# Four graph layers on 8 cores: the first rows loaded in halves, layer 0 normalised without its deviation, GpSimd's 512-wide steps in two, and all orders, owners and banks new

### What does this kernel compute?

```python
h = relu((x - mean) / sqrt(var + 1e-5))                       # ahead of each layer
# layer 0
q, k = split(h @ W_qk.T); v = h @ W_v.T                       # q, k: 64 wide
w = softmax(sum((q @ k.T) / 8 * adj, axis=-1), axis=nodes)    # one weight for each node
x = x + w * v
# layer 1: attention of 8 heads, scores times 2 * adj, softmax, context, projection
# layer 2
x = x + (adj @ (h @ W + b)) / adj.sum(-1)
# layer 3
e = leaky_relu(sj[None, :] + si[:, None] + ab); alpha = adj * exp(e); T = alpha / alpha.sum(-1)
x = x + relu(h @ Wk0 + (T @ h) @ Wk1 + (T @ T @ h) @ Wk2 + biases)
```

### Which lines change?

The first graph's rows are loaded as two halves with a semaphore each, and the statistics of the first half start when it is there. All loads get new places in SyncE's order: both halves of x first, then the q/k weights, layer 0's value weights, and then the first adjacency tile (before: q/k weights, x, adjacency, value weights). In layer 0 the normalised tile is relu(x - mean), made without the deviation; the deviation, a positive factor of each row, is multiplied in where q and k leave PSUM (`qk0`) and into the softmax weight (`w_prob`). On GpSimd the 512-wide subtractions and products are issued as two of 256 (`by_half`). `DUE`, `OWNER`, `FIRST_BANK` and `IDLE` are new throughout, and both banks of `hid_mm` are told apart in what frees them.

```diff
--- before.py
+++ after.py
@@ -26,80 +26,82 @@
 
 
 DUE = {
-    "load_wqk": (0,), "load_x": (50, 530, 690, 1273), "load_adj": (210, 769, 1115, 2431),
-    "stats0": (353, 833, 993, 1576), "load_w": (370, 927, 848, 1036, 1352, 1194, 2589, 2948, 2510),
-    "moments0": (431, 959, 1071, 1721), "rstd0": (464, 992, 1104, 1765), "adj_turn": (525, 1084, 1449, 2759),
-    "norm0": (579, 1212, 1277, 1981), "adj_t": (630, 1203, 1570, 2865), "turn0": (668, 1300, 1406, 2253),
-    "split_hi": (673, 1252, 1151, 1358, 1687, 2440, 2914, 3251, 2813), "adj_hi": (693, 1304, 1634, 3014),
-    "split_lo": (735, 2170, 1511, 1638, 2110, 2491, 3868, 3994, 3668), "xt0_hi": (773, 1410, 1522, 2383),
-    "adj_lo": (826, 1387, 2297, 3242), "v0_mm": (850, 1491, 1806, 2613), "xt0_lo": (899, 1473, 1850, 2811),
...
+    "load_x": (0, 4, 5, 10), "load_wqk": (1,), "load_w": (2, 9, 8, 12, 14, 16, 18, 19, 20),
+    "load_adj": (3, 6, 11, 13), "load_bqk": (7,), "load_rows": (15,), "load_edge": (17,),
+    "stats0": (383, 776, 842, 1204), "moments0": (461, 909, 925, 1424), "norm0": (489, 941, 1060, 1451),
+    "rstd0": (494, 1168, 966, 1751), "split_hi": (554, 1108, 1006, 1382, 1589, 1928, 2237, 2494, 2441),
+    "turn0": (573, 1116, 1181, 1892), "split_lo": (621, 1263, 1072, 1587, 1690, 2054, 2369, 3197, 3038),
+    "adj_turn": (625, 946, 1461, 1957), "xt0_hi": (637, 1180, 1244, 1956), "adj_t": (689, 1059, 1540, 2021),
+    "xt0_lo": (716, 1271, 1330, 2185), "v0_mm": (735, 1250, 1505, 2091), "adj_hi": (752, 1132, 1642, 2135),
+    "adj_lo": (823, 1406, 1846, 2512), "v0_ml": (875, 1391, 1821, 2307), "qk0": (967, 1500, 1912, 2424),
...
 OWNER = {
-    "norm0": "VVGV", "adj_t": "SSSS", "split_hi": "VSSSSVSSS", "adj_hi": "SSSS", "split_lo": "VGGGVGGGV",
-    "adj_lo": "GGGG", "qk0": "SVSS", "norm1": "VVGG", "q1": "SVSS", "k1": "SVVV", "v1": "SVVS", "x1_bias": "VVGG",
-    "pt": "SSSSSSVSVVSSVSSSVVVSVSVVSSSSSSVS", "s_wide": "GGGV", "r": "VSSV", "c_hi": "SSSS", "c_lo": "VGGG",
-    "x2_bias": "GGGG", "norm2": "GVVG", "norm3": "GVGG", "alpha": "VGVV", "alpha_hi": "SVSS", "xw1": "VVSS",
-    "alpha_lo": "VGGV", "y1_hi": "SVSV", "xw0": "SSSS", "y1_lo": "GGGV", "xw0_bias": "VVVG",
+    "split_hi": "VSSSSVSSS", "split_lo": "VGVGVVGGG", "adj_t": "SSSS", "adj_hi": "SVSS", "adj_lo": "GGGG",
+    "norm0": "VVGV", "qk0": "SSSV", "x1_bias": "GGGV", "norm1": "GVSS", "q1": "SSSS", "k1": "SSSV", "v1": "SSVV",
+    "pt": "SVSVSVVSSVVSSSVSVSSVSSVVSSSSSSSS", "s_wide": "GVVG", "r": "VSSS", "c_hi": "VVSV", "c_lo": "VGGV",
+    "x2_bias": "GGGG", "norm2": "GGGV", "norm3": "VVVG", "alpha": "VGGV", "alpha_hi": "SVVS", "alpha_lo": "GVVV",
+    "xw1": "SSSS", "y1_hi": "SSSS", "y1_lo": "VVVG", "xw0": "SSSS", "xw0_bias": "GGVV",
 }
 
 
 FIRST_BANK = {
...
 }
...
@@ -111,7 +113,7 @@
 }
 WIDE = ("v0_mm", "xw2_mm", "y1_mm", "hid_mm")
 ON_TENSOR = ("adj_turn", "turn0", "v0_mm", "v0_ml", "near_mm")
-IDLE = (20, 2, 5)
+IDLE = (20, 3, 3)
 
 
 EACH = {"edge_dots": 3, "masked": HEADS, "neg": HEADS, "exp": HEADS, "heads_turn": HEADS, "pt": HEADS, "scores": 2, "context": 2,
@@ -141,8 +143,8 @@
         return []
     freed = FREED_BY[step]
     first = FIRST_BANK[step][g if step == "context" else place(step, g, part)]
-    at = part if freed == "pt" else 1 if freed == "hid" else 0
-    return [(first + n, freed, g, at) for n in range(2 if step in WIDE else 1)]
+    return [(first + n, freed, g, part if freed == "pt" else n if freed == "hid" else 0)
+            for n in range(2 if step in WIDE else 1)]
 
 
 def uses_before(plan):
@@ -235,6 +237,7 @@
         work = ctx.enter_context(nc.psum_tensor("work", [P, BANKS, BANK], F32))
 
         s_x = [sem(f"s_x_in{g}") for g in range(G)]
+        s_x_rest = sem("s_x_rest_in0")
         s_adj = [sem(f"s_adj_in{g}") for g in range(G)]
         s_weights = [sem(f"s_weight_in{n}") for n in range(len(W_NAMES))]
         s_bias_in, s_bias_rows, s_edge_rows = sem("s_bias_in"), sem("s_bias_rows"), sem("s_edge_rows")
@@ -324,7 +327,10 @@
                 return ap.rearrange("(o n) -> o n", o=1).broadcast_to([P, ap.shape[0]])
 
             for _, step, g, h in PLAN:
-                if step == "load_x":
+                if step == "load_x" and g == 0:
+                    sp.dma_start(x_even[:, 0, 0], x[0, 0:P, :]).then_inc(s_x[0], 16)
+                    sp.dma_start(x_even[:, 0, 1], x[0, P:N, :]).then_inc(s_x_rest, 16)
+                elif step == "load_x":
                     sp.dma_start(x_even[:, g], x[g].rearrange("(t p) d -> p t d", p=P)).then_inc(s_x[g], 16)
                 if step == "load_adj":
                     sp.dma_start(adj_n[:, g], adj[g].rearrange("(t p) d -> p t d", p=P)).then_inc(s_adj[g], 16)
@@ -365,6 +371,11 @@
                     last = nc.gpsimd.tensor_tensor(dst[:, r, :], src[:, r, :], row[:, :], ALU.add)
                 last.then_inc(done_at, 1)
 
+            def by_half(dst, a, b, op, done_at):
+                for r in range(NT):
+                    last = nc.gpsimd.tensor_tensor(dst[:, r, :], a[:, r, :], b[:, r, :], op)
+                last.then_inc(done_at, 1)
+
             made = [0]
 
             def then(ins):
@@ -378,8 +389,7 @@
                 if step == "split_lo":
                     hl = w_hl[W_NAMES[g]]
                     pool.wait_ge(*done("split_hi", g))
-                    nc.gpsimd.tensor_tensor(hl[:, 1, :, 0:D], early[g], hl[:, 0, :, 0:D].bitcast(F32), ALU.subtract)\
-                        .then_inc(signal(step, g), 1)
+                    by_half(hl[:, 1, :, 0:D], early[g], hl[:, 0, :, 0:D].bitcast(F32), ALU.subtract, signal(step, g))
                 if step == "bksum":
                     pool.wait_ge(s_edge_rows, 16 * (4 + HOPS))
                     then(nc.gpsimd.tensor_tensor(bk_row[:, :], edge_rows[:, 1], edge_rows[:, 2], ALU.add))
@@ -391,8 +401,8 @@
                 for n in range(4):
                     if step == f"rstd{n}":
                         pool.wait_ge(*done(f"moments{n}", g))
-                        owner = owned(f"norm{n}", g)
-                        if owner in "GS":
+                        owner = owned(f"norm{n}", g) if n > 0 else ""
+                        if owner in ("G", "S"):
                             nc.gpsimd.tensor_scalar(mean_neg[:, g, n], moments[:, g, n, :, 0], -1.0, 0.0, ALU.mult, ALU.add)
                         then(nc.gpsimd.tensor_scalar(var_eps[:, g, n], moments[:, g, n, :, 1], 1.0, EPS, ALU.mult, ALU.add))
                         last = nc.gpsimd.tensor_tensor(rstd[:, g, n], var_eps[:, g, n], half[:, :], ALU.pow)
@@ -400,7 +410,13 @@
                             then(last)
                             last = nc.gpsimd.tensor_tensor(mean_rstd[:, g, n], mean_neg[:, g, n], rstd[:, g, n], ALU.mult)
                         last.then_inc(signal(step, g), 1)
-                    if step == f"norm{n}":
+                    if step == "norm0" and n == 0:
+                        pool.wait_ge(*done("moments0", g))
+                        for r in range(NT):
+                            last = nc.gpsimd.tensor_scalar(x_norm(g)[:, r, :], x_in(0, g)[:, r, :], moments[:, g, 0, r, 0:1],
+                                                           0.0, ALU.subtract, ALU.max)
+                        last.then_inc(signal(step, g), 1)
+                    elif step == f"norm{n}":
                         pool.wait_ge(*done(f"rstd{n}", g))
                         for r in range(NT):
                             last = nc.gpsimd.tensor_scalar(x_norm(g)[:, r, :], x_in(n, g)[:, r, :], mean_neg[:, g, n, r:r + 1],
@@ -421,23 +437,21 @@
                                             1.0, 0.0, ALU.mult, ALU.add).then_inc(signal(step, g), 1)
                 if step == "c_lo":
                     pool.wait_ge(*done("c_hi", g))
-                    nc.gpsimd.tensor_tensor(left_hl[:, g, 1, :, 0:N], spare[:, g, 1], left_hl[:, g, 0, :, 0:N].bitcast(F32),
-                                            ALU.subtract).then_inc(signal(step, g), 1)
+                    by_half(left_hl[:, g, 1, :, 0:N], spare[:, g, 1], left_hl[:, g, 0, :, 0:N].bitcast(F32), ALU.subtract,
+                            signal(step, g))
                 if step == "adj_lo":
                     pool.wait_ge(*done("adj_hi", g))
-                    nc.gpsimd.tensor_tensor(adj_hl[:, g, 1], adj_t[:, g], adj_hl[:, g, 0].bitcast(F32), ALU.subtract)\
-                        .then_inc(signal(step, g), 1)
+                    by_half(adj_hl[:, g, 1], adj_t[:, g], adj_hl[:, g, 0].bitcast(F32), ALU.subtract, signal(step, g))
                 if step == "alpha":
                     pool.wait_ge(*done("e_exp", g))
-                    nc.gpsimd.tensor_tensor(spare[:, g, 0], spare[:, g, 1], adj_t[:, g], ALU.mult).then_inc(signal(step, g), 1)
+                    by_half(spare[:, g, 0], spare[:, g, 1], adj_t[:, g], ALU.mult, signal(step, g))
                 if step == "alpha_lo":
                     pool.wait_ge(*done("alpha_hi", g))
```

(84 more changed lines are left out.)

### Where does the old version spend its time?

How to read it: one execution, slowest core, us unless ns; L and a number is a source line. 1 busy time by engine, 2 the same in 40 slices (tenths; PEclk the granted TensorE clock), 3 DMA queues, 4 the chain that set the end, 5 groups by cost and what they waited for, 6 DMA issues and landing times.

```text
span 143.4 us, 3352 instructions; the slowest of 8 cores (139.4 to 143.4 us)
## 1 busy us (share of the span) xinstructions
PE 130.1 (91%) x1120; PEld 116.7 (81%) x1120; DVE 122.8 (86%) x413; ACT 88.3 (62%) x243; POOL 69.4 (48%) x133
## 2 busy tenths in 40 slices
PE   5839999799993999999999999999999999987980
PEld 5729998698892688698768897998799999987980
DVE  1298399999999698999999999979779768999894
ACT  3130971486991497998899989694461715655410
POOL 2234789176792029310386461774037967621350
PEclk9996899999999599999999999999999999999997
DMA  3999999300000000000000000000000000011104
GB/s 96 245 313 282 195 238 199 86 0 0 7 0 0 0 0 7 2 5 0 0 0 5 2 2 5 0 0 0 5 0 0 5 0 0 2 37 58 57 0 146
DMA packets 7500, 7.16 MB, mean 50 GB/s; under 512 B 694, under 2 KB 7356, under 8 KB 7484
## 3 DMA queue, kind: packets, MB, share of 16 engines
q1 hardware_dynamic: 7484, 6.95, 17.9%
HBM read 5.90 MB, written 1.05 MB: 48 GB/s over the span
## 4 chain that ended last, share of the span: by engine, by line
PE 56%; DVE 29%; DMA 4%; issue 4%; ACT 3%; SPq 1%; POOL 1%; DVEq 0%; ACTq 0%
PE work L861 31%; PE work L847 12%; PE work L950 6%; PE work L965 6%; DMA heads<-in_L_gnn_W_v 4%; DVE spare L834 2%; DVE rows L564 2%; DVE x_even L839 2%; DVE spare L660 2%; DVE x_even L564 2%; DVE spare L598 2%; DVE stats L650 2%; DVE xt_hl L665 2%; DVE x_odd L598 2%; DVE heads L729 1%
## 5 line engine op out<-in xcount | busy, mean ns | idle before, releaser
L499 ACT ACTIVATE heads<-heads,s_neg 128x256 f32<-128x256 f32 x64 | 31.6, 500 | 0.3 <-POOL s_neg L389 0.3
L729 DVE CUSTOM_DVE_ANT_0 heads<-work,adj_n 128x256 f32<-128x256 f32 x64 | 23.3, 414 | 1.6 <-PE work L950 1.6
L847 PE MATMUL work<-ident,heads 128*128 128x128 f32 x128 | 18.4, 275 | 2.1 <-DVE k_cols L713 2.1
L861 PE MATMUL work<-w_h,xt_hl 128*128 128x256 f32 (+1 forms) x144 | 19.8, 283 | 0.4 <-DVE xt_hl L665 0.4
L861 PE MATMUL work<-w_v,xt_hl 128*128 128x384 f32 (+1 forms) x96 | 17.9, 331 | 2.0 <-DVE w_v L626 1.8
L861 PEld LDWEIGHTS work<-w_h,xt_hl 128*128 128x128 f32 x144 | 18.0, 189 | 1.0 <-DVE xt_hl L665 1.0
L847 PEld LDWEIGHTS work<-ident,heads 128*128 128x128 f32 x128 | 14.4, 140 | 4.1 <-DVE k_cols L713 2.3
L861 PEld LDWEIGHTS work<-w_v,xt_hl 128*128 128x128 f32 x96 | 14.8, 195 | 3.1 <-DVE w_v L626 2.1
L389 POOL TENSOR_SCALAR s_neg<-s_top 128x2 f32<-128x2 f32 x32 | 6.1, 195 | 21.7 <-DVE s_top L729 21.6
L861 PE MATMUL work<-left_hl,adj_hl 128*128 128x258 f32 (+1 forms) x96 | 13.8, 288 | 0.8 <-DVE left_hl L803 0.8
L509 ACT ACTIVATE heads<-work 128x512 f32<-128x512 f32 x21 | 11.9, 590 | 2.0 <-PE work L847 1.9
(11 more groups left out here) (142 smaller groups left out, 304.1 us busy)
## 6 DMA issues: line engine op xcount, KB each, us to landing
x_even<-in_x SPq DMA_DIRECT2D x4, 256.0 KB, 6.6
adj_n<-in_adj SPq DMA_DIRECT2D x4, 256.0 KB, 6.7
heads<-in_L_gnn_Wk SPq DMA_DIRECT2D x4, 256.0 KB, 8.0
out_x<-x_even SPq DMA_DIRECT2D x8, 128.0 KB, 1.7
edge_rows<-in_L_gnn_bk SPq DMA_DIRECT2D x3, 128.0 KB, 7.4
heads<-in_L_gnn_W_v SPq DMA_DIRECT2D x1, 256.0 KB, 5.9
heads<-in_L_gnn_Wq SPq DMA_DIRECT2D x1, 256.0 KB, 8.0
heads<-in_L_gnn_Wv SPq DMA_DIRECT2D x1, 256.0 KB, 6.3
```

Of the source, the lines that this page charges most:

```text
L499: last = nc.scalar.activation(row_slot(g, h)[:, at], row_slot(g, h)[:, at], ACT.Exp, bias=s_neg[:, g, h, r:r + 1], accum_out=s_sum[:, g, r ...
L729: last = nc.vector.tensor_tensor_reduce(row_slot(g, h)[:, r * N:(r + 1) * N], scores_ps(g, h)[:, r * N:(r + 1) * N], adj_n[:, g, r, :], SC ...
L847: last = nc.tensor.transpose(dst[:, k * 256 + r * P:k * 256 + (r + 1) * P], src(r, k), ident[:, :])
L861: last = nc.tensor.matmul(dst[:, r], lhs(p, k, r), rhs(q, k, r), start=begins, stop=ends)
```

### How long did it take before?

| what | value |
|---|---|
| time, median of 3 runs | 144.12 us (143.65 to 144.70) |
| span of the profiled execution, slowest core (core 2) | 143.4 us; its own time is not on the page, only this span |
| spans of the 8 cores | 139.4 to 143.4 us, mean granted clock 0.971 to 0.999 |
| TensorE busy | 130.1 us (91%) |
| VectorE, ScalarE, GpSimd busy | 122.8, 88.3, 69.4 us |
| 0 to 10 us | TensorE busy 6.30, VectorE 4.08 us, loads at 211 GB/s |
| 24 to 40 us | TensorE busy 15.02, VectorE 15.76 us |
| 44 to 60 us | TensorE busy 14.04, VectorE 14.29 us, granted clock 0.89 |
| 60 to 118 us | TensorE busy throughout |
| 118 to 130 us | TensorE busy 11.39, VectorE 11.20 of 12 us |
| 130 to 143.4 us | TensorE busy 8.89, VectorE 10.61 us, granted clock 0.94 |

### What did the forecast say?

TensorE was taken to bound the middle, 60 to 118 us, leaving gains before it and in the last 20 us: 144.1 - 1.5 - 0.7 - 0.3 = 141.6 us, range 139.7 to 144.2.

### What happened to the run time?

The edit cost 1.1% of the run time.

| | before | changed |
|---|---|---|
| time, median of 5 runs | 144.19 us (143.65 to 144.70) | 145.96 us (145.26 to 148.31) |
| ratio to the kernel before | 1 | 1.0114 (95% interval 1.0077 to 1.0151) |
| ends of the 8 cores in the profiled execution | 139.4 to 143.4 us | 137.3 to 146.4 us |
| TensorE busy, slowest core | 130.1 us | 130.4 us |

The change made the kernel 1.1% slower.

What follows compares the result with a forecast made beforehand.

Steps and rivals of the forecast that it cites:

- Start: Before layer 0's first product: value weights sooner, about 1.1 us, and their split ahead of GpSimd's adjacency step, about 1.0; sum 2.1 us.
- The first term: At the start: layer 0's value weights load ahead of the first adjacency tile, 256 KB less in front, about 1.1 us.
- the second term: At the start: the value weights' split comes ahead of GpSimd's adjacency step, which had slowed their cast; about 1.0 us more.
- 1.5 us of it reaches the stretch from 16 to 45 us: Of the start's 2.1 us, 1.5 reach this stretch, since VectorE sets it and its work hardly shrinks.
- Tail: Near the end: VectorE steps wait for half a GpSimd step, about 0.5 us less; two such collisions give 0.7 us.
- Orders and owners cancel: Turns of order and owner: VectorE gains as many steps as it gives away; 0.3 us taken from them.
- The way to the other side: TensorE waits between 45 and 60 us or in the tail, its clock falls: 3.5 us, 145.6 us; slower by over 1% 0.12.

### Why was the prediction wrong?

I had forecast 141.6 us (139.7 to 144.2), faster than before; measured were 145.96 us and a ratio of 1.0114, slower. The main cause: the change moved the splits of layer 2's and layer 3's weights forward in the orders of ScalarE, VectorE and GpSimd (the first of layer 3's from 30.5 to 25.2 us on a core that didn't wait), while layer 3's loads stood last in SyncE's order and layer 2's not far ahead of them. Each engine takes its steps in order, so the split of a weight that TensorE first used at 96.6 us in the kernel before held up layer 1's first step; ScalarE stood 5.2 us for layer 3's weights on the slowest profiled core, and TensorE 4.5 us for ScalarE. The chain that ended last on that core runs over the load of layer 3's first weights, issued at 21.5 us and landed at 33.2. With these weights issued ahead of the bias and edge rows (and GpSimd's sum of three bias rows put later), and nothing else changed, the kernel took 142.2 us, 1.3% less than the kernel before (ratio 0.987, 0.981 to 0.993) and 2.4% less than the changed kernel by the ratios; with the late loads left out 141.5 us; and the kernel before with only those splits and the bias sum moved forward took 150.7 us (1.039).

The Trainium skill, in "PSUM — Partial Sum Buffer", section "Engine vs sequencer instructions", says that the queues of these three engines are strict FIFO; the traces agree: `xt1_hi`, the rounded split of layer 1's first input, started at 33.79 us, right behind the split that had waited 5.2 us, though TensorE had made its input by 29.36 us.

- **Start: the value weights land 1.1 us sooner, their cast runs free of GpSimd, 2.1 us in all.** Right in size, and in part by luck. The first product moved from 10.98 to 8.43 us on core 2, and the median of the eight cores by 1.96 us. The first term was small: 256 KB at 211 GB/s is 1.24 us, and on core 2 the cast began 1.45 us sooner. The cast beside GpSimd's step had taken 1.39 us and took 0.29 without it, but the two had met on that one core alone: on the other seven it had taken 0.28 or 0.29, so there the second term was worth nothing. The Trainium skill's "GPSIMD Engine Reference", section "Key points", says that GpSimd shares its SBUF interfaces with VectorE and contends with some of its forms; these two durations agree. A price of the new load order was not counted: the first adjacency tile is issued later. TensorE waited 5.0 us for it on one core of the changed kernel and 1.3 us at most on the others, and 1.0 to 2.7 us with the last weights loaded first, against 0.3 to 1.6 in the kernel before and 0.6 to 2.0 in the same with its splits moved. How much of that is the order is not shown.
- **1.5 us of it reaches the stretch from 16 to 45 us, because VectorE sets that.** This is the step that failed. I had followed the load that ends the first wait and no other. The stretch was set by VectorE only as long as every load was there before its user, and the diff moved users ahead of their loads. In its place ScalarE's wait for layer 3's weights set the stretch: from 24 to 44 us VectorE was busy 10.3 us of 20 on the core that waited 5.2 us, and 18.7 on a core that did not. That core ended at 137.3 us, and in the profile of the kernel before no core ended under 139.4. With the weights loaded sooner the kernel's 142.2 us is close to the forecast of 141.6, which does not show its single terms.
- **Tail: halves on GpSimd are worth 0.7 us.** Not shown, and its mechanism not needed. With whole steps put back the kernel took 147.2 us (ratio 1.0169, 1.0104 to 1.0233), against 1.0114 (1.0077 to 1.0151): the sign fits, the intervals overlap. The VectorE step that took 1.56 us beside GpSimd in the kernel before (on three of its eight cores) took at most 0.43 us on every core of the changed kernel, and also with the whole steps: it was the new orders that kept the two apart, and not the halves.
- **Orders and owners cancel, 0.3 us.** They did not cancel in busy time: VectorE's fell from 122.8 to 116.5 us and ScalarE's rose from 88.3 to 93.0. But that was the wrong question: what counted was at which place in an engine's order a step stood against the arrival of its data.
- **The way to the other side: TensorE waits between 45 and 60 us or in the tail, and its clock falls.** The forecast gave this 3.5 us and 145.6 us (141.6 and 3.5 are 145.1). A gap and then a lower clock did come, and 145.96 us is near; but the place was 30 to 34.5 us and the cause a load, so the nearness of the number is luck. After the 4.5 us gap the granted clock on that core was 0.72 over 32 to 44 us, and 0.50 from 36 to 40, so part of that stretch ran at 1.2 GHz and not at 2.4; without the gap it was 1.00. The Trainium skill's "TensorE: Matmul & The Clock Gate", section "What's actually happening", names these two levels and says that activity releases the throttle; the rows agree with it: the clock fell behind the gap and was back at 1.00 while TensorE was busy again.

Left open: how the 2.4% divide between the gap itself and the clock behind it, and why the last loads arrive so unevenly over the cores. GpSimd's wait for the bias rows (7.0 us on the slowest core) was moved together with the weights' and never alone; that it did not count is read from the traces only. The chain does not touch it, and in the kernel before with its splits moved GpSimd waited 4.4 us at most and not at all on one core, while ScalarE waited 3.2 to 8.4 us on all eight. Putting only the splits and the bias sum back to late places in the changed kernel took 145.9 us: the waits for loads were gone, but the moved steps now held up GpSimd's `neg` steps, and ScalarE waited for these by up to 3.0 us at the start of attention, so this kernel by itself decides nothing. Open too is GpSimd's new normalisation: TensorE waited 0.9 to 2.0 us for it on all eight cores of the changed kernel, and still 1.5 us on the slowest core with the weights loaded first, with a granted clock of 0.57 from 16 to 20 us behind it. What moving it to VectorE is worth once the weights are there was not run.

### What carries over to other kernels?

When a diff moves steps within an engine's order, set each moved step that needs a load beside that load's landing on the slowest core, not only the loads at the start: one early wait for data that is needed much later stops everything behind it. A step won ahead of such a wait is given back at it; with the third graph's first normalisation moved from GpSimd to the quicker VectorE, ScalarE reached the missing weights sooner and the kernel was no faster (ratio 1.0225 against 1.0114, with intervals that just touch). The cheap cure is the order of issue, and preparation work that is not urgent should not stand ahead of urgent work in any engine's order.

### What did the runs show of the hardware?

The same issue order lands very differently on the cores of one execution. In the changed kernel core 1 had issued the last three weights by 20.4 us, core 2 by 28.3 us, with single issues of SyncE taking up to 4.22 us (a row of 128 KB; 0.43 us in the kernel before on the same core). Core 1, then core 2:

```profile
18.82 1.56 SPq L340 DMA_DIRECT2D heads<-in_L_gnn_Wk  x3
```

```profile
13.64 4.22 SPq L352 DMA_DIRECT2D edge_rows<-in_L_gnn_bv  x1
...
21.53 6.76 SPq L340 DMA_DIRECT2D heads<-in_L_gnn_Wk  x3
```

GpSimd's new normalisation is dear: subtract and max with one operand column and a constant took 1.13 to 1.89 us for 256 values a partition on the eight cores, where its old form (add and multiply with two columns) took 0.55 to 0.56 in the median on each core, and up to 1.01. Groups of the changed kernel, core 2:

```profile
L422 POOL TENSOR_SCALAR spare<-x_odd,mean_neg,rstd 128x256 f32<-128x256 f32 x10 | 6.1, 620 | 0.4
...
L416 POOL TENSOR_SCALAR spare<-x_even,moments 128x256 f32<-128x256 f32 x2 | 3.0, 1511 | 0.0
```

The same step on VectorE took 0.34 to 0.35 us at its shortest on the eight cores, and up to 0.83.
